# Twelve experts' down rows in the bf16 copy instead of eight, in a macaron of MoE, attention and MoE on eight cores

**Trace summary.** How to read it: one execution, slowest core, us unless ns; L and a number is a source line. 1 busy time by engine, 2 the same in 40 slices (tenths; PEclk the granted TensorE clock), 3 DMA queues, 4 the chain that set the end, 5 groups by cost and what they waited for, 6 DMA issues and landing times.

```text
span 2328.4 us, 29951 instructions; the slowest of 8 cores (2288.9 to 2328.4 us)
## 1 busy us (share of the span) xinstructions
PE 1726.5 (74%) x9739; PEld 851.0 (37%) x9739; DVE 869.3 (37%) x1497; ACT 564.2 (24%) x910; POOL 624.8 (27%) x710
## 2 busy tenths in 40 slices
PE   2888867887878888942575788979898989889500
PEld 1444433443434444421322343434444444444200
DVE  5566212221222222228556766312222222222266
ACT  5200112221221222226634400012222222222100
POOL 0000134333333444410100100134444444444100
PEclk9999989998998999975686799989999999999755
DMA  8997489999999999859896799979999999999398
GB/s 229 140 142 147 91 177 193 198 191 199 197 199 196 203 213 230 232 131 335 217 126 112 102 134 128 199 185 217 209 235 233 227 217 226 240 220 241 123 319 320
DMA packets 119206, 458.30 MB, mean 197 GB/s; under 512 B 44549, under 2 KB 44677, under 8 KB 97554
## 3 DMA queue, kind: packets, MB, share of 16 engines
q0 software_dynamic: 89040, 349.42, 77.8%
q1 hardware_dynamic: 27842, 98.57, 12.2%
q10 hardware_dynamic: 2176, 8.39, 1.2%
HBM read 1393.69 MB, written 158.33 MB: 667 GB/s over the span
## 4 chain that ended last, share of the span: by engine, by line
PE 42%; DMA 39%; DVE 11%; issue 5%; ACT 3%; ACTq 1%; DVEq 0%; SPq 0%; POOLq 0%
DMA wT<-wall,idxwi 19%; PE pa L392 10%; PE pa L403 8%; PE pb L372 8%; DMA wT<-pout_d 7%; DMA xfm<-wall,idxwi 6%; DMA x_sb<-wall,idxwi 5%; PE pb L322 5%; DVE x_sb L923 3%; PE pa L304 2%; PE pb L347 2%; PE pa L292 2%; DMA xln_d<-xln 1%; PE pb L356 1%; DVE wT L780 1%
## 5 line engine op out<-in xcount | busy, mean ns | idle before, releaser
L892 DVE COPY hfm<-pb 128x512 bf16<-128x512 bf16 x192 | 81.6, 425 | 816.1 <-PE pb L356 785.6
L392 PE MATMUL pa<-wT,xgT 128*128 128x512 bf16 x912 | 244.1, 416 | 120.4 <-DMA wT<-wall,idxwi 117.9
L1058 ACT ACTIVATE sG<-pa 128x512 bf16<-128x512 f32 x192 | 114.6, 597 | 546.0 <-PE pa L392 535.1
L907 DVE TENSOR_TENSOR sG<-pa,sG 128x512 bf16<-128x512 f32 x192 | 132.8, 692 | 238.7 <-PE pa L403 220.1
L403 PE MATMUL pa<-wT,xgT 128*128 128x512 bf16 x912 | 217.7, 382 | 0.0
L372 PE MATMUL pb<-wT,hfm 128*128 128x512 bf16 x912 | 215.4, 379 | 0.0
L923 DVE SCALAR_TENSOR_TENSOR x_sb<-wT,w4a,x_sb 128x1024 f32<-128x1024 f32 x128 | 164.4, 1284 | 94.4 <-DMA wT<-pout_d 84.1
L392 PEld LDWEIGHTS pa<-wT,xgT 128*128 128x128 bf16 x912 | 92.1, 104 | 251.3 <-issue 164.0
L1048 ACT COPY spool<-pb 128x512 f32<-128x512 f32 x156 | 91.2, 585 | 231.9 <-PE pb L372 230.8
L1048 ACT COPY xfm<-pb 128x512 f32<-128x512 f32 x152 | 89.0, 585 | 233.8 <-PE pb L372 229.1
L392 PE MATMUL pa<-xfm,xgT 128*128 128x512 bf16 x336 | 94.8, 433 | 64.7 <-DMA xfm<-wall,idxwi 64.7
(11 more groups left out here) (230 smaller groups left out, 2382.4 us busy)
## 6 DMA issues: line engine op xcount, KB each, us to landing
wT<-wall POOLq DMA_DIRECT2D x38, 2048.0 KB
wT<-pout_d SPq DMA_DIRECT2D x22, 2048.0 KB, 16.3
wcache<-wall POOLq DMA_DIRECT2D x32, 1024.0 KB, 83.5
xfm<-wall POOLq DMA_DIRECT2D x14, 2048.0 KB
x_sb<-wall POOLq DMA_DIRECT2D x12, 2048.0 KB
wT<-wcache POOLq DMA_DIRECT2D x24, 1024.0 KB
wT<-pout_d SPq DMA_DIRECT2D x20, 1024.0 KB, 13.8
wT<-wall POOLq DMA_DIRECT2D x14, 1024.0 KB
```

Source lines behind the costliest of these rows:

```text
L392: i_ = te.matmul(pGU[k % 2][:, 0:512], xT[:, 128 * kk:128 * (kk + 1)], wL[b][:, 512 * kk:512 * (kk + 1)], start=(kk == 0), stop=(kk == KC ...
L907: v.tensor_mul(out=hb[q], in0=pGU[2 + q][:, 0:512], in1=sG[:, 512 * q:512 * (q + 1)]).then_inc(S["sp_mul"], 1)
L1058: s.activation(out=sG[:, 512 * q:512 * (q + 1)], in_=pGU[q][:, 0:512], func=AF.Silu).then_inc(S["sp_act"], 1)
```

**Old kernel.**

| | us |
|---|---|
| time, median of 3 | 2324.96 (2321.69 to 2326.42) |
| the profiled execution's own time | 2330.0 |
| its span, slowest core (3) | 2328.4 |
| PE / DVE / POOL / ACT busy | 1726.5 / 869.3 / 624.8 / 564.2 |
| queue q0 (GpSimd's), share of 16 DMA engines | 77.8% |
| chain that ended last: PE / DMA | 42% / 39% |

**Computes.**

```python
x = x + 0.5 * ffn(layernorm(x))      # block 1
x = x + attn(layernorm(x))           # one causal head of 128
x = x + 0.5 * ffn(layernorm(x))      # block 2, same weights

def ffn(h):                          # 32 experts, hidden 512, 4 of 32 per token
    topk_idx, topk_w = route(h)      # sigmoid scores, 2 of 4 groups, top 4
    e_out = [(silu(h @ gate_w[e].T) * (h @ up_w[e].T)) @ down_w[e].T for e in range(32)]
    mixed = sum(topk_w[k] * e_out[topk_idx[k]] for k in range(4))
    shared = (silu(h @ sgate.T) * (h @ sup.T)) @ sdown.T     # hidden 1024
    return mixed + shared
```

**Patch.**

`EARLY` falls from 24 to 20. The casts of experts 20 to 23 move from the second group to the first, and block 1 reads these four experts' down rows from the copy.

```diff
@@ -34,7 +34,7 @@
 GN = [len(range(b, NG, NL)) for b in range(NL)]
 VIRT = 128
-EARLY = 24
+EARLY = 20
 XB = 5
 MX = 5
```

**Estimate beforehand.** The prediction took the DMA queue to set the pace in both expert stages. From 2325 us it took 13.7 for reads, added 2 for block 1's later start and took 1 for later relief: 2312 us, range 2305 to 2321.

**After the run.** The edit saved 0.54% of the run time.

The kernel with the change takes 2314.28 us (median of 5, 2311.92 to 2380.84) against 2326.42 us for the kernel before in the same session (2321.69 to 2328.94). The ratio is 0.9946, with a 95% interval of 0.9932 to 0.9961. That is faster by 0.54%, or 12.6 us (0.0054 x 2326.42; the interval allows 9 to 16 us). In some executions of every session the cores of a die run some per cent longer at a lower granted clock (one of the five here, 2380.84 us); ratios leave these out, medians hold them, so a ratio can differ a little from the quotient of the medians.

A forecast was written before the change was run, and what follows sets the result against it.

The forecast's parts named there:

- reads worth 13.7 us: Block 1 expert stage: four more experts read down rows from the bf16 copy, 3.4 us each, -13.7 us in all.
- early casts nearly hidden: First shared stage: four more casts, 40 us of the queue, nearly fit 38 us of idle DMA time from 180 to 282 us.
- relief later: Second shared stage: 40 us fewer casts let block 2's first loads go earlier, worth 0 to 2 us, counted as -1.
- charge of 2 us: Start of block 1: +2 us for a later start, as the four early casts only nearly fit the idle time.
- strongest way to slower: Start of block 1: idle time not usable, first expert loads wait for 40 us of casts, 2351 us; chance of slower 0.05.
- price of a cast: DMA queue: one cast costs some 10.1 us, from the last of sixteen landing 161.7 us after issue; four cost 40 us.

**Why the prediction was right.**

It forecast 2312 us, within 2305 to 2321; measured were 2314.28 us. The forecast gain of 13 us met 12.6 us. The path to it was right: reads worth 13.7 us, early casts nearly hidden, relief later worth next to nothing. The close match of the sums is in part luck. The stages measured 12.9, 0 and 0 us where the sum had 13.7 gained, 2 lost and 1 gained, and these small errors cancel; the interval of the gain is 9 to 16 us wide.

- **Main cause: four down-row transfers with half the bytes to read, in a stage that runs at the DMA queue's pace.** The step said that an expert with its down rows from the bf16 copy takes 3.4 us less than one with f32 rows (48.9 against 42.1 us from one wait for weights to the next, which is two experts), so four are worth 13.7 us. With the halved reads alone and the casts left in place the kernel ran at 0.9942 of the time before, against 0.9946 for the whole change. The expert stage of block 1 got 737.5 - 724.6 = 12.9 us shorter (mean of eight cores), 3.2 us per expert, and the time from wait to wait in that stretch fell from about 48 to 41.8 us. The bytes read from HBM fell by 4.2 MB. The copy also spares the load its conversion from f32 to bf16. Bytes and conversion change together in every kernel here, so which of them sets the 3.2 us is not shown.
- **The rate that this makes.** 1.05 MB less to read in 3.2 us is some 330 GB/s. The Trainium skill, DMA: Bandwidth & Descriptors, section "Where 436 GB/s comes from", puts the HBM limit of one core at about 358 GB/s; 1.05 MB at that rate would be an estimate of 2.9 us per expert, so the measured 3.2 us is near it and slightly longer. That this limit sets the pace is an inference, as no run varied it.
- **The four early casts are hidden.** The step set 40 us of casts against 38 us of idle DMA time between 180 and 282 us and charged 2 us. The DMA share in those windows rose from 0.56 to 1.01 and from 0.78 to 0.92, and block 1's first expert step began 3.0 us after the shared expert on average, as before. The first step there that waits for a weight transfer came 60.5 us after it, against 60.4 us before. With four extra early casts and nothing else changed the ratio was 0.9992 (0.9956 to 1.0029). The charge of 2 us was a small size error: with the casts moved and the reads as before, the expert stage changed by -0.2 us, with the four extra casts by +1.2 us, both within the scatter of some 2 us.
- **The idle time is what hides them.** The strongest way to slower said that the idle time could not be used, that four early casts would delay block 1 by their whole 40 us, and that the time would be 2351 us. It was wrong for four casts and right for the next four. With eight extra early casts the kernel took 2366.67 us, 35.9 us more, and TensorE waited 36.6 us for the first tokens and the first two experts' weights (core 3 of one execution). The price of a cast was somewhat too high: the prediction took 10.1 us from one landing (161.7 us for sixteen), while four more early casts moved the last early landing by 36.9 us, 9.2 us each. Eight of them less 38 us of idle time make 8 x 9.2 - 38 = 36 us, against 42 us by the prediction's price.
- **Why later transfers suffer at all.** With eight extra early casts the first token gather, issued at 206.5 us, held TensorE until 279 us, and the second expert's gate and up rows, issued at 253.6 us, until 312 us. Nothing in the program makes these transfers wait for the casts except the queue that they share. The Trainium skill, DMA: Bandwidth & Descriptors, section "Two DMAs through the same engine are not ordered", states that descriptors within one queue of one engine start in order; by that rule, the first expert loads stand behind every cast issued before them, and the trace agrees.
- **No worth of the relief in the second shared stage shows.** The step counted -1 us for four casts fewer there. GpSimd's wait of 35.2 us for the casts ahead of block 2 went away, but the gathers then waited 19.0 us for row indices. TensorE was at the shared expert all that time: block 2's first gate step starts 2.9 us after it in every core of every kernel, with the relief or without. Moving the casts alone gave 0.9992 (0.9964 to 1.0020). A contribution of 1 us either way can't be told from these runs.

**What to carry to other kernels.**

Price a transfer in the stage where it runs. A cast here costs some 9 to 10 us of the DMA engines and each use of its result saves only 3.2 to 3.4 us, so it pays only where the engines would be idle, and once the idle time (38 us here) is filled, the next casts cost nearly their full length. (The change makes no more casts than before. It moves four and uses their results once more.) Before moving background transfers forward, add up the idle DMA share of the windows between them and the first urgent transfer of the same queue. A long wait of an issuing engine that disappears is no gain when the engine behind it was busy with other work all that time.

**What the runs showed of the hardware.**

- A full DMA share does not mean one data rate. In windows with many casts from DRAM to DRAM (180 to 253 us) the share was 1.00 to 1.01 at 121 to 157 GB/s; in the expert stage of the kernel before it was 1.01 to 1.02 at 192 to 199 GB/s, and 1.01 to 1.02 at 223 to 225 GB/s where all down rows came from the bf16 copy. The rate counts what lands, so idle engine time has to be read from the share.
- TensorE's mean granted clock was lower in some cores while the queue was full. With four extra early casts, cores 4 and 5 had 0.81 to 0.83 from 180 to 282 us and their shared expert ended at 280 us instead of 264 to 271 us; core 3 of the same run, equally full, had 0.95 and 1.00. With eight extra casts, cores 0, 1, 4 and 5 had 0.78 to 0.82. The kernel with the change has a share of 1.00 to 1.01 from 180 to 253 us too, and a clock of 0.95 to 1.00 in all eight cores. What makes the clock lower was not tried and stays open.

The kernel with four extra casts, core 4, the windows of 180 to 282 us:

```profile
180.00:253.00 73.00, 71.78 (x292) 30.81 (x291) 32.40 (x56) 7.76 (x13) 5.40 (x7) 0.82 1.00 152
253.00:282.00 29.00, 26.54 (x105) 10.82 (x104) 7.60 (x11) 1.20 (x2) 1.91 (x3) 0.81 0.77 130
```

PE did less in the same stretch than core 6 of the kernel after (292 matmuls against 327 in the first window) at a higher busy time.
